# Self products spread over seven target spans, all neighbour sums behind the last span, weight splits and low halves begun later

### What does this kernel compute?

```python
h = jnp.maximum(_layernorm(x), 0.0)
# layer 0: messages by edge type, summed at the target, and a self product by node type
xr = jnp.einsum('nd,rde->rne', h, W_rel)
agg = segment_sum(xr[edge_type, src] + b_rel[edge_type], dst, 625)
xs = jnp.einsum('nd,tde->tne', h, W_self)
x = x + relu(xs[node_type, arange(625)] + b_self[node_type] + agg)
h = jnp.maximum(_layernorm(x), 0.0)
# layer 1: attention over the edges, 8 heads of 64
Q, K, V = split(h @ W_qkv.T + b_qkv)
scores = einsum('ehd,ehd->eh', Q[dst], K[src]) / sqrt(64)
out = segment_sum(softmax_by_target(scores)[:, :, None] * V[src], dst, 625)
x = x + out @ W_ff.T + b_ff
```

### What was edited?

The self products and their transposes go into windows 8 to 17 (windows 8, 9, 11, 12, 14, 15 and 17, one in each) instead of 6 to 12. No count or z product is left inside the windows: both counts and the z products of types 0 and 1 follow the last window. The general pass for windows with more than six chunks, which this input does not take, is asked for once instead of once for each half. ScalarE writes the high halves of h16 in windows 9 to 13 instead of 1 to 5 (GpSimd's low halves follow each), the high half of the first W_rel after the last window, and that of the second before the z products of type 1; both came right behind the pipe before.

```diff
-    PIPE_AT, PIPE_STEP = 6, 1
+    PIPE_FROM, PIPE_OVER = 8, 11
...
-        side = {w: [] for w in range(NW)}
-        first_half = [("cnt", 0, 0)] + [("z", 0, dt, 0) for dt in range(KD)]
-        for n, u in enumerate(first_half):
-            side[NW - len(first_half) + n].append(u)
...
-        schedule = [u for u in [("cnt", 1, 0)] + z_units(0) + z_units(1) if u not in first_half]
+        schedule = [("cnt", 0, 0), ("cnt", 1, 0)] + z_units(0) + z_units(1)
...
-        pipe = [("turn", 0), ("turn", 1)]
+        pipe_side = {w: [] for w in range(NW)}
+        pipe_side[PIPE_FROM] += [("turn", 0), ("turn", 1)]
         for t in range(SORTED):
-            pipe += [("self", t)] + [("turn", t + 2)] * (t + 2 < SORTED)
+            pipe_side[PIPE_FROM + t * PIPE_OVER // SORTED] += [("self", t)] + [("turn", t + 2)] * (t + 2 < SORTED)
+        pipe = [u for w in range(NW) for u in pipe_side[w]]
         pipe_no = {u: n for n, u in enumerate(pipe)}
-        pipe_side = {w: [] for w in range(NW)}
-        for n, u in enumerate(pipe):
-            pipe_side[PIPE_AT + max(n - 1, 0) * PIPE_STEP // 2].append(u)
...
                 if w >= 1:
                     for u in pipe_side[w - 1]:
                         pipe_copy(u)
-                        if u == pipe[-1]:
-                            weights_hi(0)
-                            weights_hi(1)
-                    for u in side[w - 1]:
-                        unit_part(u)
                     store_window(w)
...
-                if 1 <= w < 1 + NT:
-                    h16_hi(w - 1)
-            for u in side[NW - 1]:
-                unit_part(u)
+                if 9 <= w < 9 + NT:
+                    h16_hi(w - 9)
+            weights_hi(0)
             n_ln = 0
             for u in schedule:
-                if u == ("z", 2, 0, 0):
-                    weights_hi(2)
+                if u in (("z", 1, 0, 0), ("z", 2, 0, 0)):
+                    weights_hi(u[1])
...
-            def all_groups(half):
+            def all_groups():
                 with dve.If(widest > G):
-                    dve.wait_ge(s_adj, stored[half])
-                    for w in range(half * NW // 2, (half + 1) * NW // 2):
+                    dve.wait_ge(s_adj, NW)
+                    for w in range(NW):
...
-                nc.vector.engine_nop().then_inc(s_half, 1)
+                nc.vector.engine_nop().then_inc(s_whole, 1)
...
-                for u in side[w]:
-                    unit_part(u)
+            all_groups()
...
-            def all_chunks(half):
+            def all_chunks():
                 with pe.If(widest > G):
-                    pe.wait_ge(s_adj, stored[half])
-                    for w in range(half * NW // 2, (half + 1) * NW // 2):
+                    pe.wait_ge(s_adj, NW)
+                    for w in range(NW):
...
-            def adjacency_of(half):
-                pe.wait_ge(s_adj, NW // 2 * (half + 1))
-                pe.wait_ge(s_half, half + 1)
...
                     cols = slice(half * HALF, (half + 1) * HALF)
-                    adjacency_of(half)
                     if half == 0:
+                        pe.wait_ge(s_adj, NW)
+                        pe.wait_ge(s_whole, 1)
...
-                if w + 1 in stored:
-                    all_chunks(stored.index(w + 1))
                 for u in pipe_side[w]:
                     pipe_unit(u)
-                for u in side[w]:
-                    unit(u)
...
+            all_chunks()
```

More of the change, by code:

```diff
@@ L211, in gnn_kernel @@
         s_stored = sem("s_stored")
-        s_half = sem("s_half")
+        s_whole = sem("s_whole")
         s_adj = sem("s_adj")
@@ L292, in gnn_kernel @@
         schedule += [("q", a, half) for a in range(KD) for half in range(2)]
-        ring = [u for w in range(NW) for u in side[w]] + [u for u in schedule if u[0] not in ("gemm", "sum", "ln")]
+        ring = [u for u in schedule if u[0] not in ("gemm", "sum", "ln")]
         number = {u: n for n, u in enumerate(ring)}
@@ L351, in gnn_kernel @@
         b_raw = ybuf[0:BROWS, 0, :]
-        stored = [NW - len(first_half) + 1, NW]
         block = ctx.enter_context(nc.Block())
@@ L975, in _ @@
                     widest = dve.value_load(bounds[0:1, 2, NW:NW + 1], min_val=1, max_val=EC)
-                if w + 1 in stored:
-                    all_groups(stored.index(w + 1))
                 if w < NW - 2:
```

### Where does the old version spend its time?

The page is one execution under the profiler, slowest core; times in us unless marked ns, Lnnn a source line. Parts: engine busy times, 40 slices in busy tenths (PEclk is TensorE's granted clock), DMA queues, the critical chain, the costliest instruction groups (busy, mean ns, idle before and its releaser), DMA issues.

```text
span 333.5 us, 5488 instructions
## 1 busy us (share of the span) xinstructions
PE 302.0 (91%) x2006; PEld 228.6 (69%) x2006; DVE 201.2 (60%) x471; ACT 143.0 (43%) x282; POOL 71.7 (22%) x97
## 2 busy tenths in 40 slices
PE   2757699996699999999999999999799999999994
PEld 2512344442356778868788789999688888888883
DVE  5999944557794324434446962784976556565721
ACT  1155213236032332253342451677876466565721
POOL 6059500005840004470001330320001002020202
PEclk9999789998599999999999999999999999999999
DMA  5852894110740000003520000000000000000000
GB/s 173 281 186 100 267 392 154 38 64 33 253 152 13 2 1 3 2 2 128 149 103 2 0 0 3 0 2 1 0 2 0 34 2 2 32 2 33 1 33 28
DMA packets 10970, 22.29 MB, mean 67 GB/s; under 512 B 950, under 2 KB 966, under 8 KB 10938
## 3 DMA queue, kind: packets, MB, share of 16 engines
q1 hardware_dynamic: 8772, 16.80, 14.5%
q0 software_dynamic: 800, 2.62, 2.2%
q10 hardware_dynamic: 1366, 2.45, 2.1%
HBM read 15.60 MB, written 6.26 MB: 66 GB/s over the span
## 4 chain that ended last, share of the span: by engine, by line
PE 78%; DVE 14%; issue 2%; ACT 2%; DMA 2%; POOL 0%; DVEq 0%
PE banks L1260 13%; PE banks L1246 8%; PE banks L1206 8%; PE banks L1151 8%; PE banks L1349 7%; PE banks L1335 7%; PE banks L1324 7%; DVE key_hot L833 6%; PE banks L1099 6%; PE banks L1369 5%; DVE row_hot L840 3%; PE banks L1192 2%; DMA raw<-in_L_gnn_W_qkv_dram 2%; PE banks L1359 2%; PE banks L1236 1%
## 5 line engine op out<-in xcount | busy, mean ns | idle before, releaser
L1099 PE MATMUL banks<-key_hot,row_hot 128*128 128x480 f16 x120 | 35.8, 438 | 14.7 <-DVE key_hot L833 12.3
L1019 DVE CUSTOM_DVE_ANT_0 s_sb<-banks,mask_add 128x640 f32<-128x640 f32 x40 | 32.6, 822 | 22.2 <-PE banks L1324 22.1
L833 DVE TENSOR_SCALAR key_hot<-iota,picked 128x480 f16<-128x480 f16 x120 | 41.2, 410 | 0.0
L673 ACT ACTIVATE p_sb<-s_sb,neg_max 128x640 f32<-128x640 f32 x40 | 32.9, 823 | 17.3 <-DVE neg_max L1019 17.3
L1099 PEld LDWEIGHTS banks<-key_hot,row_hot 128*128 128x128 f16 x120 | 12.7, 108 | 36.8 <-DVE key_hot L833 15.7
L1206 PE MATMUL banks<-adjT,h 128*128 128x320 f16 x240 | 33.8, 299 | 0.6 <-DVE zT_even L892 0.6
L840 DVE TENSOR_TENSOR row_hot<-iota,picked_row 128x768 f16<-128x768 f16 x20 | 21.9, 1097 | 18.9 <-PE banks L1099 18.9
L1206 PEld LDWEIGHTS banks<-adjT,h 128*128 128x128 f16 x240 | 23.2, 98 | 10.4 <-DVE zT_even L892 1.2
L1335 PE MATMUL banks<-ident,p_sb 128*128 128x128 f32 x200 | 29.6, 275 | 0.2 <-ACT pT L680 0.2
L1260 PE MATMUL banks<-w_hl,zT_even 128*128 128x512 f32 x120 | 29.2, 394 | 0.0
L497 POOL TENSOR_TENSOR msgT<-msg_f,msgT 128x128 fp32r<-128x128 f32 x20 | 8.6, 460 | 95.7 <-ACT msgT L694 95.7
(11 more groups left out here) (176 smaller groups left out, 473.3 us busy)
## 6 DMA issues: line engine op xcount, KB each, us to landing
w_self<-in_L_gnn_W_self_dram SPq DMA_DIRECT2D x3, 1024.0 KB, 9.4
raw<-in_L_gnn_W_rel_dram SPq DMA_DIRECT2D x3, 1024.0 KB, 14.6
raw<-in_L_gnn_W_qkv_dram SPq DMA_DIRECT2D x3, 1024.0 KB, 5.2
sorted_rows<-zero_rows ACTq DMA_DIRECT2D x1, 1792.0 KB, 10.9
self_rows<-hs SPq DMA_DIRECT2D x7, 256.0 KB, 2.0
hs<-sorted_rows SPq DMA_DIRECT2D x1, 1280.0 KB, 7.2
xs<-in_x_dram SPq DMA_DIRECT2D x1, 1024.0 KB
raw<-in_L_gnn_W_ff_dram SPq DMA_DIRECT2D x1, 1024.0 KB, 5.4
```

Source lines behind the costliest of these rows:

```text
L673: nc.scalar.activation(p_sb[:, n % NPR, :], s_sb[:, n % NS, :], ACT.Exp, scale=-1.0, bias=neg_max[:, it, h:h + 1], accum_out=denom[:, it, ...
L833: return nc.vector.tensor_scalar(to_key, iota[:], float(KEYS * w), key, ALU.add, ALU.is_equal)
L1019: nc.vector.tensor_tensor_reduce(s_sb[:, n % NS, :].rearrange("p (a j) -> p a j", a=2), banks[:, c:c + 2, 0:HALF], mask_add[:, it, :].rear ...
L1099: mm(banks[:, w % 2, 0:KEYS], row_hot[:, w % 2, k, :], key_hot[:, w % 2, k, :], start=(k == 0), stop=True, skip_group_check=True).then_inc ...
```

### What were the times without the change?

| What | Before |
|---|---|
| median of three runs | 335.44 us |
| profiled execution, its own time | 335.22 us |
| its span in the profile | 333.5 us |
| TensorE (PE) busy | 302.0 us, 91% |
| VectorE (DVE) busy | 201.2 us, 60% |
| ScalarE (ACT) busy | 143.0 us, 43% |
| GpSimd (POOL) busy | 71.7 us, 22% |
| mean granted clock of TensorE | 0.974 |
| granted clock at 45 to 75 us, 75 to 85 us, 85 to 95 us | 1.00, 0.81, 0.68 |
| one group of one-hots at 21.39 us (L840, then L833 x6) | 0.86 + 1.53 us |
| count products of the first half of the targets (L1192 x15, at 87.32 us) | 4.05 us |
| the same of the second half (at 103.36 us) | 2.04 us |
| first gemm (L1299) begins | 121.70 us |

### What did the forecast say?

VectorE and TensorE alternate as limits before; TensorE was to bound the windows from about 39.4 to 82.4 us. With store, counts and z products the first gemm starts near 110 instead of 121.7 us; 11 us taken: 324.4 us, range 322.3 to 328.5.

### Faster or slower?

The kernel now needs 4.2% less time.

The changed kernel takes 321.24 us (median of four runs, 321.10 to 321.58), the kernel before beside it 335.51 us: a ratio of 0.9577, 95% interval 0.9552 to 0.9602, or 14.3 us less. The profiled execution took 321.26 us with a span of 319.5 us (before 335.22 and 333.5). The first gemm begins at 107.57 us in the chain instead of 121.70, 14.1 us earlier, and the spans differ by 14.0 us: the whole gain arises ahead of it, and what follows only shifts. A ratio leaves out executions more than 1.5% above the fastest of their kernel.

The account below looks back on a forecast made before the run.

Parts of the forecast that it names:

- Time lost while GpSimd works out the low halves: Before the pipe: five key one-hots take 5.77 us instead of about 1.3; moved to windows 9 to 13, where VectorE has slack.
- TensorE as the limit from the first transpose to the last window: From about 39.4 us TensorE sets the pace up to the last window, ending the windows at 82.4 us.
- VectorE's own pace of 2.4 us for a group: Windows without a pipe product run at VectorE's pace, some 2.4 us per one-hot group against 1.22 us of counting.
- whether they would be ready in time for the gemms: Both weight splits, moved later, were to end well before the gemms that use them.
- the opening transposes and the first self product: At the start of the pipe: opening transposes 1.7 us, first self product 5.1 us.
- The gap behind the last store: After the last window the last store is exposed, about 1.2 us.
- The microsecond held back: Only 11 of the 12 us gained ahead of the first gemm were counted, as some window will still wait.
- The counts: In the general pass behind the windows: two counts, 4.4 us.
- sixteen z products: In the general pass behind the windows: sixteen z products at 1.36 us each, 21.7 us.
- The feared loss: Gap behind last store lowers the clock; whole 26 us pass at half speed, about 350 us; chance of slower 0.03.

### Why was the prediction right in direction and too small?

The main cause of the 14.3 us is that work of GpSimd and ScalarE left the windows in which VectorE's one-hots set the pace of TensorE. Going from the kernel before to the changed one step by step: moving the two weight splits behind the last window takes 335.2 us to 327.4; spreading the self products, which by itself puts both splits behind the last one-hot, 326.4; with all z products behind the windows and the second split later, 327.0; and moving the low halves of h16 from windows 1 to 5 into windows 9 to 13, 321.2. So some 7.9 and 5.7 us of about 14 come from the two moves of side work. These shares hold for this order. The share of the spread is open: with everything else changed, putting the self products back costs 3.7 to 6.6 us in three executions (324.98 to 327.88 us; a fourth took 331.69), and no run spread them with the splits left among the one-hots. Nor did a run move GpSimd's subtractions without ScalarE's copies. The trace of the kernel before shows both at work behind the pipe: TensorE waits 2.32 us for a store that ScalarE's copies hold up, and six key one-hots take 5.66 us instead of 1.61 beside the subtractions.

Point by point.

- Time lost while GpSimd works out the low halves, to be hidden in windows with slack: right. GpSimd still costs VectorE 4.5 us in the changed kernel (groups of 2.50, 3.41, 2.51 and 2.52 us against 1.61), and TensorE waits for none of it. The Trainium skill, SBUF — State Buffer, section "Who interferes with whom", says that VectorE's two-port modes and GpSimd contend for one pair of memory ports, and that the second instruction to start is held until the first has ended; the trace agrees for the key one-hots, with about 0.9 us lost by VectorE for each of the five subtractions. Whether these one-hots run in such a mode no row shows. A row one-hot was held longer than by one subtraction: with the weight splits alone moved, one took 5.79 us instead of 0.95 and ended 0.8 us after the last of four subtractions in a row (4.48 us).
- TensorE as the limit from the first transpose to the last window: right. The windows were to end at 82.4 us and ended at 80.4, with TensorE busy 36.10 of 36.10 us from 44.3 us up to there.
- What was not named: the weight splits. The prediction put the loss outside windows 6 to 12 down to VectorE's own pace of 2.4 us for a group, and asked of the splits only whether they would be ready in time for the gemms. Its sum held their gain all the same, since it built the new order from undisturbed prices; moved alone they bring 7.9 us. So about half of the gain was in the number without its cause being named.
- The term that failed most: the opening transposes and the first self product were put at 1.7 + 5.1 us, as they ran before at a mean granted clock of 0.67. In the changed kernel it reads 1.00 there, and from 39.25 to 44.27 us they take 5.0 us, 1.8 less. That was a price of a disturbed stretch, carried into one that the change had cleared. In the traced executions the slow level goes with the low halves in windows 1 to 5. In the kernel before, with the weight splits alone moved, and with the self products alone spread, the granted clock was 0.76 between 32 and 46 us. With the low halves put back into the changed kernel, the count products took 0.56 to 0.61 us each until 44.4 us and 0.37 from there. With the low halves alone moved, and in the changed kernel, the granted clock was 1.00. Of the four kernels with early low halves, only in the kernel before did the slow stretch fall on the opening self product; what sets its length and place is not settled. A wait can cost the same: with both moves of side work but no spread, TensorE waited 1.95 us for the sorted rows, and the opening pair took 1.93 and 4.44 us.
- The gap behind the last store, put at 1.2 us from no row, was 0.71.
- The microsecond held back for "some window will still wait" was not needed: none waits.
- The counts took 4.7 us (4.4 forecast) and sixteen z products 21.73 us (21.7). Together these terms bring the first gemm from the forecast 109.7 us to 107.6, and with the microsecond held back they make up the 3.2 us between 324.4 and 321.2.
- The feared loss, the whole pass at the clock's lower level, did not come: the gap is short, and the granted clock reads 1.00 from 44 to 108 us.

### What carries over to other kernels?

When two engines interfere, moving the side work is worth most where the disturbed engine sets the pace, and it need not end the interference: it can go where that engine has slack and the limiting engine has other work. A new order is best summed from undisturbed prices: a row at a lowered clock, or beside a disturbing engine, belongs to the old order. To learn what each part of a joint change brings, one part alone and one part undone are both needed, as the shares depend on the order.

### What had not been expected

- GpSimd's issue of one indirect scatter of the sorted rows took between 0.96 and 5.20 us; a gather issued behind the windows took 0.94 to 0.99. In the kernel before one took 5.20 us while VectorE wrote one-hots (GpSimd's timeline of the kernel before):

```profile
24.21 5.20 POOL L454 DMA_INDIRECT sorted_rows<-in,place_u  x1 [0.30 <-issue]
```

  The Trainium skill, SBUF — State Buffer, section "SBUF: two separate sides", says that GpSimd cannot write the descriptors of its transfers while VectorE holds the shared ports; the traces fit only in part, since with the low halves put back four scatters took 0.96 to 1.01 us beside one-hots too, and no run isolates it. The length of these issues moves the landing of the rows (they are fetched at 33.8 us in the kernel before, at 27.8 with the low halves put back), which the pipe at window 6 can meet (a wait of 1.95 us with both moves of side work alone). The changed kernel, whose pipe begins two windows later, shows no such wait, and its four runs lie within 0.5 us.
- Six count products took 2.56 to 2.58 us between 18 and 25 us, and 1.22 us later, while the granted clock reads 1.00 in both stretches. The durations show TensorE's slow level there where the clock's column does not, and with the low halves put back the same holds up to 44.4 us; so early in a span the durations are the surer reading. TensorE's timeline and the stretch in the changed kernel:

```profile
18.50 2.58 PE L1083 MATMUL banks<-key_hot,row_hot 128*128 128x480 f16 x6 [2.97 <-DVE key_hot L820]
```
```profile
15.00:30.00 15.00, 9.36 (x25) 3.40 (x26) 14.36 (x55) 5.64 (x9) 8.30 (x5) 1.00 0.52 193
```
